# Two-tensor VectorE forms and a finer start in a fused attention and mixture-of-experts kernel

## The edit

Several VectorE operations with one tensor operand become operations with two, the second a broadcast column. All masks of batch 0 go to VectorE: four pairs of heads in the setup, four pairs in turn 0. The mask row has two buffers. There are eight band transfers of two heads. The split of the first weights (1168 columns) runs in two parts, and the setup's query rounds run in another order, both token tiles of the first half of the columns first; the setup's other steps on VectorE are reordered, and the first step of turn 0 takes a probability transpose first.

```diff
+HEAD_PARTS = [(0, 512), (512, HEAD)]
 # mask_row: [P, SW] -> [P, 2, SW], indexed by b % 2; bias_loaded: one semaphore per pair
-            for g in range(GROUPS):
-                band = bass.AP(rel_dram.tensor, 4 * g * REL, [[1, P], [REL, 4], [1, S]])
+            for g in range(PAIRS):
+                band = bass.AP(rel_dram.tensor, 2 * g * REL, [[1, P], [REL, 2], [1, S]])
...
+            return (r // 2, r % 2) if b != -1 else (r % 2, r // 2)    # q_part: tile, half
 # TensorE, setup
+            pe.wait_ge(head_lo, 2)
+            q_round(2, -1, first)
+            q_round(3, -1, first)
             hidden_transposes(1)
-            q_round(2, -1, first)
+            kv_round(-1, first)
             pe.wait_ge(net_dve, HT1_COPIED)
             nc.tensor.matmul(bank_pv[0:HEADS, 0:S], mat("w2m"), hT, start=True, stop=True).then_inc(net_pe, 1)
-            q_round(3, -1, first)
-            kv_round(-1, first)
 # ScalarE, setup
-            nc.scalar.activation(w_hi[:, 0:HEAD], stage_head, ACT.Copy).then_inc(head_hi, 1)
+            for a, b in HEAD_PARTS:
+                nc.scalar.activation(w_hi[:, a:b], stage_head[:, a:b], ACT.Copy).then_inc(head_hi, 1)
 # TensorE and ScalarE, turn 0, h == 0: p_transposes(0, 0) and copy_pt(0, 0) come first
 # GpSimd, setup
-            for g in range(2):
+            for g in range(GROUPS):
                 normalise_q(g, -1, first)
-            for h in range(HALF, HEADS):
-                if h % 4 == 0:
-                    pool.wait_ge(bias_loaded[h // 4], 16)
-                batch_mask(h, -1, 1 + HALF if h == HALF else 1)
-                if h in (HALF + 1, HALF + 3):
-                    normalise_q(2 + (h - HALF) // 2, -1, first)
 # VectorE; output_scale and the bias network's scaling as normalise_x
             def take_mask(b):
-                wait(dve, batch_bias, (b + 1) * HEADS)
-                V.tensor_scalar(mask_row[:, SB1:SB1 + S], mask_u8[:, b + 1, :], -BIG, BIG, ALU.mult, ALU.add)
-                V.tensor_scalar(mask_row[:, SB0:SB0 + P], mask_u8[:, b + 1, 0:P], -BIG, BIG, ALU.mult,
-                                ALU.add).then_inc(mask_ready, 1)
+                wait(dve, batch_bias, (b - 1) * HEADS)
+                mask = mask_row[:, (b + 1) % 2, :]
+                for at, w in ((SB1, S), (SB0, P)):
+                    i = V.scalar_tensor_tensor(out=mask[:, at:at + w], in0=mask_u8[:, b + 1, 0:w], scalar=-BIG,
+                                               in1=big[:].broadcast_to([P, w]), op0=ALU.mult, op1=ALU.add)
+                i.then_inc(mask_ready, 1)
+            def first_masks(p):
+                dve.wait_ge(bias_loaded[p], 16)
+                for h in (2 * p, 2 * p + 1):
+                    mask_bias(V, h, 0).then_inc(first_bias, 1)
             def normalise_x(b):
-                    i = V.tensor_scalar(xn[:, t, :], x_sb[:, n, :], x_mv[:, n, 0:1], x_rstd[:, bass.ds(n, 1)],
-                                        ALU.subtract, ALU.mult)
+                    i = V.scalar_tensor_tensor(out=xn[:, t, :], in0=x_sb[:, n, :], scalar=x_mv[:, n, 0:1],
+                                               in1=x_rstd[:, n:n + 1].broadcast_to([P, D]),
+                                               op0=ALU.subtract, op1=ALU.mult)
 # normalise_k
-                    i = V.tensor_scalar(kn[:, t, :].rearrange("p (c d) -> p c d", c=2),
+                    i = V.tensor_tensor(kn[:, t, :].rearrange("p (c d) -> p c d", c=2),
...
 # route_begin: the logits are scaled straight from PSUM into both tiles, one chained step less
 # VectorE, turn 0: at h in (0, 2, 4, 6) first_masks(4 + h // 2); normalise_x(0), shift_values(0) now in the setup
 # VectorE, setup, after the second layer of the bias network (take_mask(-1) now inside that layer)
+            sum_squares(1, -1)
+            sum_squares(2, -1)
             dve.wait_ge(net_pe, HW2)
             V.tensor_scalar(rel[:, 0:S], bank_pv[0:HEADS, 0:S], col("b2", HEADS), -1.0, ALU.add,
                             ALU.mult).then_inc(rel_ready, 1)
...
-            dve.wait_ge(head_lo, 1)
-            for g in range(2):
-                dve.wait_ge(bias_loaded[g], 16)
-                for h in range(4 * g, 4 * g + 4):
-                    mask_bias(V, h).then_inc(half_bias, 1)
-                    if h == 5:
-                        score_min(0, 0)
-                        score_min(1, 0)
+            normalise_x(0)
+            dve.wait_ge(head_lo, 2)
+            first_masks(0)
+            first_masks(1)
+            score_min(0, 0)
+            score_min(1, 0)
+            first_masks(2)
             score_min(2, 0)
             score_min(3, 0)
+            first_masks(3)
```

More of the change, by code:

```diff
@@ L84 @@
 LAST_STEPS = 3
-ROUTE_STEPS = 8
+ROUTE_STEPS = 14
 def offsets(parts):
@@ L145, in __init__, with start @@
         self.eng, self.sem, self.per = eng, sem, per
-    def start(self, b):
-        self.b, self.k = b, 0
+    def start(self, b, k=0):
+        self.b, self.k = b, k
     def link(self, ins):
@@ L153, in link, with end @@
         self.eng.wait_ge(self.sem, self.b * self.per + self.k)
-    def end(self):
-        assert self.k == self.per, (self.k, self.per)
+    def end(self, k=None):
+        assert self.k == (self.per if k is None else k), (self.k, self.per)
 def build(nc, x_in, mask_in, split_in, down_in, rows_in, krows_in, cols_in, mats_in, sel_dram, rel_dram, out):
@@ L183, in build @@
         mask_u8 = sb("mask_u8", [P, B, S], U8)
-        mask_row, idle = sb("mask_row", [P, SW]), sb("idle", [P, HEADS + 2])
+        mask_row, idle = sb("mask_row", [P, 2, SW]), sb("idle", [P, HEADS + 2])
         x_stat, x_mv = sb("x_stat", [P, B * T, 6]), sb("x_mv", [P, B * T, 2])
         x_var, x_rstd = sb("x_var", [P, B * T]), sb("x_rstd", [P, B * T])
-        minus_half = sb("minus_half", [P, B * T])
+        minus_half, big = sb("minus_half", [P, B * T]), sb("big", [P, 1])
         kscale = sb("kscale", [P, 1])
@@ L274, in build, with mask_bias, q_part @@
         sel_in = probT[0:E].rearrange("p a s -> p (a s)")[:, 0:E // 2 * P]
-        def mask_bias(engine, h):
-            engine.tensor_tensor(bias_b[:, h, SB1:SB1 + S + 1], bias_all[:, h, :], mask_row[:, SB1:SB1 + S + 1], ALU.add)
+        def mask_bias(engine, h, b):
+            mask = mask_row[:, b % 2, :]
+            engine.tensor_tensor(bias_b[:, h, SB1:SB1 + S + 1], bias_all[:, h, :], mask[:, SB1:SB1 + S + 1], ALU.add)
             return engine.tensor_tensor(bias_b[:, h, SB0:SB0 + P + 1], bias_all[:, h, P:S + 1],
-                                        mask_row[:, SB0:SB0 + P + 1], ALU.add)
+                                        mask[:, SB0:SB0 + P + 1], ALU.add)
+        def q_part(r, b):
+            return (r // 2, r % 2) if b != -1 else (r % 2, r // 2)
         ld_small, ld_mats, ld_krows, ld_x0, ld_x = (sem(n) for n in ("ld_small", "ld_mats", "ld_krows", "ld_x0", "ld_x"))
@@ L288, in build @@
         rel_stored, out_stored = sem("rel_stored"), sem("out_stored")
-        bias_loaded = [sem(f"bias_loaded{g}") for g in range(GROUPS)]
+        bias_loaded = [sem(f"bias_loaded{g}") for g in range(PAIRS)]
         hi_split, lo_split = sem("hi_split"), sem("lo_split")
@@ L293, in build @@
         net_pe, net_act, net_dve, rel_ready = sem("net_pe"), sem("net_act"), sem("net_dve"), sem("rel_ready")
-        set_pe, set_act, set_dve = sem("set_pe"), sem("set_act"), sem("set_dve")
+        set_pe, set_act, set_dve, set_big = sem("set_pe"), sem("set_act"), sem("set_dve"), sem("set_big")
         steps_norm, steps_route, steps_last = (sem(n) for n in ("steps_norm", "steps_route", "steps_last"))
@@ L304, in build @@
         kn_ready, val_ready = sem("kn_ready"), sem("val_ready")
-        batch_bias, mask_ready, half_bias = sem("batch_bias"), sem("mask_ready"), sem("half_bias")
+        batch_bias, mask_ready, first_bias = sem("batch_bias"), sem("mask_ready"), sem("first_bias")
         s_full, s_read, p_ready = sem("s_full"), sem("s_read"), sem("p_ready")
@@ L369, in _ @@
             sp.wait_ge(rel_stored, 16)
-            for g in range(GROUPS):
-                band = bass.AP(rel_dram.tensor, 4 * g * REL, [[1, P], [REL, 4], [1, S]])
-                sp.dma_start(bias_all[:, 4 * g:4 * g + 4, 0:S], band).then_inc(bias_loaded[g], 16)
+            for g in range(PAIRS):
+                band = bass.AP(rel_dram.tensor, 2 * g * REL, [[1, P], [REL, 2], [1, S]])
+                sp.dma_start(bias_all[:, 2 * g:2 * g + 2, 0:S], band).then_inc(bias_loaded[g], 16)
             sp.dma_start(down[:], down_in).then_inc(ld_down, 16)
@@ L482, in q_round @@
                     take_m(f"Q{r}", b, has)
-                t, c = r // 2, r % 2 * 512
+                t, c = q_part(r, b)
+                c *= 512
                 split3(dst[:], xnT_hi[:, t * P:(t + 1) * P], xnT_lo[:, t * P:(t + 1) * P],
@@ L595, in turn @@
                 for h in range(HEADS):
+                    if att and h == 0 and b == 0:
+                        p_transposes(0, 0)
                     if att and h == 0:
```

(117 more changed lines are left out.)

## The computation

```python
xn = ln(x, g_norm)
q = l2norm((xn @ Wq).reshape(b, n, 16, 64).transpose(0, 2, 1, 3)) * q_scale
k, v = split(xn @ Wkv)                     # one null key and value in front
k = l2norm(k) * k_scale
sim = einsum("bhid,bjd->bhij", q, k) * 8 + rel_pos_bias(n)   # h = silu(ln(..)) twice, then @ w2
sim = where(causal & mask, sim, -big)
x = x + moe0(ln(softmax(sim) @ v @ Wout, g_out))   # 8 experts, top 2, and a shared one
x = x + layer1(x)                                  # 8 experts, top 2, a shared one, then a layer norm
```

## Baseline

| what | value |
|---|---|
| median of 3 runs | 611.15 us (608.7 to 611.37) |
| the profiled execution's own time | 604.27 us |
| its span in the profile | 602.2 us |
| busy: TensorE, VectorE | 526.3 us (87%), 417.2 us (69%) |
| busy: ScalarE, GpSimd | 318.4 us (53%), 272.7 us (45%) |
| chain of waits | TensorE 54%, VectorE 18%, issue 10%, ScalarE 6%, GpSimd 6%, DMA 4% |
| TensorE busy, tenths in 40 slices | 2578678999999999999999999999998979988975 |
| GpSimd busy, the same | 2596999453650826263643566172636220202000 |

### One profiled run, no edit

The page is one execution under the profiler, slowest core; times in us unless marked ns, Lnnn a source line. Parts: engine busy times, 40 slices in busy tenths (PEclk is TensorE's granted clock), DMA queues, the critical chain, the costliest instruction groups (busy, mean ns, idle before and its releaser), DMA issues.

```text
span 602.2 us, 12662 instructions
## 1 busy us (share of the span) xinstructions
PE 526.3 (87%) x4084; PEld 436.8 (73%) x4084; DVE 417.2 (69%) x1723; ACT 318.4 (53%) x1010; POOL 272.7 (45%) x373
## 2 busy tenths in 40 slices
PE   2578678999999999999999999998999979988975
PEld 1345445788878878888788887886888767877975
DVE  4873734696558976797769856887668665765765
ACT  2357675556555574556555656566455645541211
POOL 2596999453650826263643566172636220202000
PEclk9859788999989999999999999999999999999898
DMA  7440430100001020101010010102010201010000
GB/s 197 136 180 8 121 89 20 37 1 23 15 2 37 2 45 1 38 1 46 2 36 2 14 33 1 37 2 46 1 38 1 46 1 37 2 36 10 0 10 10
DMA packets 26497, 20.51 MB, mean 34 GB/s; under 512 B 1448, under 2 KB 24504, under 8 KB 26304
## 3 DMA queue, kind: packets, MB, share of 16 engines
q1 hardware_dynamic: 26432, 19.71, 12.6%
HBM read 18.50 MB, written 1.20 MB: 33 GB/s over the span
## 4 chain that ended last, share of the span: by engine, by line
PE 54%; DVE 18%; issue 10%; ACT 6%; POOL 6%; DMA 4%; SPq 0%; DVEq 0%; POOLq 0%; ACTq 0%
PE bank_d L544 8%; PE bank_s L425 7%; PE bank_m L466 5%; PE bank_pv L449 4%; PE bank_g L400 4%; DVE hid L1246 3%; PE bank_g L402 2%; ACT act_g L828 2%; PE bank_g L401 2%; PE bank_d L573 2%; POOL bias_b L279 2%; DVE acc L1269 2%; DVE prob L1089 2%; DMA hid<-in_split 2%; PE bank_u L400 2%
## 5 line engine op out<-in xcount | busy, mean ns | idle before, releaser
L809 ACT ACTIVATE prob<-prob,s_min 128x129 f32<-128x129 f32 (+1 forms) x256 | 114.3, 451 | 46.0 <-DVE s_min L1089 45.9
L1089 DVE CUSTOM_DVE_ANT_0 prob<-bank_s,bias_b 128x129 f32<-128x129 f32 (+1 forms) x256 | 80.7, 353 | 16.5 <-issue 16.3
L279 POOL TENSOR_TENSOR bias_b<-bias_all,mask_row 128x257 f32<-128x257 f32 x120 | 84.4, 703 | 14.7 <-DVE mask_row L1132 12.5
L818 ACT ACTIVATE probT<-bank_pt 128x384 f32<-128x384 f32 x128 | 62.1, 485 | 37.5 <-PE bank_pt L437 37.4
L544 PE MATMUL bank_d<-down,hid 128*128 128x128 f32 x576 | 77.2, 277 | 2.2 <-DVE acc L1269 1.6
L425 PE MATMUL bank_s<-kT,qT 64*128 64x129 f32 (+1 forms) x512 | 63.8, 370 | 16.7 <-DVE s_min L1089 15.6
L983 POOL TENSOR_TENSOR oT<-oT,r_rep 128x1024 f32<-128x1024 f32 x16 | 38.1, 2384 | 80.8 <-DMA r_rep<-bias_by_distance 79.4
L544 PEld LDWEIGHTS bank_d<-down,hid 128*128 128x128 f32 x576 | 70.0, 192 | 4.3 <-DVE acc L1269 4.2
L976 POOL TENSOR_TENSOR qn<-q_raw,rn 128x512 f32<-128x512 f32 x32 | 33.4, 1044 | 86.5 <-DVE rn L1069 86.5
L828 ACT ACTIVATE act_g<-bank_g 128x512 f32<-128x512 f32 x72 | 42.3, 588 | 55.5 <-PE bank_g L402 55.5
L1246 DVE SCALAR_TENSOR_TENSOR hid<-act_g,bank_g 128x512 f32<-128x512 f32 x72 | 49.0, 681 | 30.8 <-ACT act_g L828 29.9
(11 more groups left out here) (223 smaller groups left out, 1376.8 us busy)
## 6 DMA issues: line engine op xcount, KB each, us to landing
r_rep<-bias_by_distance SPq DMA_DIRECT2D x32, 256.0 KB, 4.3
hid<-in_split SPq DMA_DIRECT2D x9, 295.0 KB, 2.9
bias_all<-bias_by_distance SPq DMA_DIRECT2D x4, 512.0 KB, 5.8
down<-in_down SPq DMA_DIRECT2D x1, 1984.0 KB, 11.3
out<-norm SPq DMA_DIRECT2D x8, 128.0 KB, 4.0
x_sb<-in_x SPq DMA_DIRECT2D x1, 768.0 KB, 8.6
bias_b<-in_split SPq DMA_DIRECT2D x1, 584.0 KB, 6.1
oT<-in_rows SPq DMA_DIRECT2D x1, 384.0 KB, 6.7
```

The costliest lines, as they stand in the source:

```text
L279: engine.tensor_tensor(bias_b[:, h, SB1:SB1 + S + 1], bias_all[:, h, :], mask_row[:, SB1:SB1 + S + 1], ALU.add)
L809: i = nc.scalar.activation(p[:, at:at + w], p[:, at:at + w], ACT.Exp, scale=-1.0, bias=s_min[:, n % PROBS, t:t + 1], accum_out=s_sum[:, t, ...
L818: nc.scalar.activation(probT[:, h % 4, :], bank_pt[:, 0:3 * P], ACT.Copy).then_inc(pt_copied, 1)
L1089: i = V.tensor_tensor_reduce(out=prob[:, n % PROBS, at:at + w], in0=bank_s[h % 2][:, at:at + w], in1=bias_b[:, h, at:at + w], scale=1.0, s ...
```

## A guess before measuring

It took TensorE as busy 90% or more from batch 1, with gaps in the setup and batch 0. Terms of 3.5 and about 3 us, together 6.5 off 611.15, gave 604.5 us, range 598.5 to 609.5.

## On the chip

The edit saved 1.5% of the run time.

The changed kernel took 600.75 us (median of 4 runs, 599.38 to 602.44), the kernel before, beside it on the same chip, 609.92 us: a ratio of 0.985, 95% interval 0.981 to 0.989, so about 9 us faster. The execution profiled after the change took 599.78 us, with a span of 598.0 us. The one profiled before was a quick one of its kind (604.27 us), so the two traces differ by only 4.2 us of span. Medians here are of all runs; the ratios leave out runs in which the granted clock was disturbed.

The account below looks back on a forecast made before the run.

Parts of the forecast that it names:

- 3.5 us in the setup and batch 0: Setup and batch 0: GpSimd's first weight piece, at 57.17 us, moves along with the earlier scores; 3.5 us taken.
- 3 us in the later turns: Seven later turns that still prepare a batch: x, k, mask row and y lose stalls, about 3 us in all.
- forms with two tensor operands take away VectorE's standing still beside GpSimd: VectorE: single-tensor forms that stand still while GpSimd works are removed; x takes 0.60 and 1.84 us, k 2.17 us.
- 1.2 and 1.5 us off VectorE's queue: Normalisations of x and k, ahead of batch 0's score of head 4: about 1.2 and 1.5 us less on VectorE.
- head 4's score 2 to 4 us earlier: Batch 0: head 4's score, at 41.25 us before, comes 2 to 4 us earlier.
- GpSimd's masks of batch 1 would start earlier and collide with VectorE's masks of batch 0: Batch 0: large mask halves cost 1.26 for 0.42 us, scores come 3 us later, about 614 us; slower given 0.07.
- where the forecast had four: Batch 0: four of VectorE's eight added masks fall before head 4's score and can eat half of what is won.
- The band loads, which the same fear had later too: Setup: band loads released later by two sums now ahead of them, 0.67 us each; part of the 614 us case.
- 0.4 us each: Seven later turns: stalls of 1 to 1.5 us each, mostly hidden by TensorE, so 0.4 us a turn.

## Looking back

### Why the forecast was right, and where its reasons failed

The forecast of 604.5 us, faster, with a range of 598.5 to 609.5 held: 600.75 us. The way there was in part luck. Of its two terms, 3.5 us in the setup and batch 0 and 3 us in the later turns, the first did not show and the second, in the two traces compared, is more than twice as large; the two errors pull opposite ways.

The main cause that the runs show is an instruction that the forecast did not name. In the middle turns VectorE copied the second router's 16 columns of candidates between two SBUF tiles, and that copy stood until GpSimd had finished scaling the attention output, up to 2.35 us, on the path that sets the turn. The changed kernel reads the logits from PSUM instead, in 0.17 us or less. That step alone, in the kernel before, brought it to 603.52 us against 609.45 (ratio 0.990, 0.983 to 0.996). The whole change without it took 605.6 us (ratio 0.992, 0.987 to 0.997). So, by the middles of these intervals, it is worth between about half and two thirds of the gain of 1.5%; the intervals overlap. The rest seems to come with the other changed forms, since all the forms with the old setup had a ratio of 0.986 (0.978 to 0.994); their shares were not measured one by one.

Point by point:

- The forecast held that forms with two tensor operands take away VectorE's standing still beside GpSimd. This step failed. The same copy as a two-tensor form between SBUF tiles waited 1.67 us for GpSimd and the kernel took 609.12 us against 610.14 (ratio 0.999). What helped was the operand's place: with one input in PSUM the candidates took 0.16 us in the middle of a GpSimd scaling of 2.40 us. The Trainium skill, SBUF — State Buffer, section Who interferes with whom, says that a VectorE instruction with two SBUF inputs contends with a GpSimd instruction that reads SBUF, and one with a single SBUF input outside the 2-port modes does not; these durations agree. The chained step that went with the copy is not told apart from this by the time, but undisturbed turns put it at some 1 us in all (an estimate from 0.14 us in each of seven turns). The wait also moved in part rather than went: in the changed kernel the router's next instruction with two SBUF inputs stood 0.90 us in one turn.
- The forecast took 1.2 and 1.5 us off VectorE's queue by faster normalisations of x and k, and so head 4's score 2 to 4 us earlier. The normalisations took 1.19 instead of 1.84 and 1.34 instead of 2.17 us, and the mask row and scaling inside the bias network took 2.9 us and delayed its result. The score stood at 42.52 us with the new setup, at 41.82 and 41.83 us in two kernels that kept all or nearly all of it, and with the old setup, in five traces, at 41.25, 43.04, 43.38, 43.89 and 46.01 us. A gain of 1.5 us on average is well within that spread, and all the forms with the old setup had nearly the ratio of the whole change. So a small gain in the setup is neither shown nor excluded.
- The forecast feared that GpSimd's masks of batch 1 would start earlier and collide with VectorE's masks of batch 0, a way by which the time would be about 614 us. They began at 43.84 us, not earlier than the 42.61 us of before, since their mask row is still built in turn 0. So VectorE's masks ahead of head 4's score ran undisturbed (0.41 us for the large half), and two of the eight added ones lay there, where the forecast had four. Later ones took up to 0.96 us beside GpSimd's. The band loads, which the same fear had later too, were indeed released 3.3 us later (23.17 against 19.86 us), but head 4's score moved by only 1.3 us in this pair.
- The forecast put the gain in the later turns at 0.4 us each, from stalls in x, k, the mask row and y. The term was mis-sized: from turn 1 to turn 8 the turns fell from 449.9 to 443.6 us, 6.3 us or 0.9 us a turn, half of it the copy's waits. The four named operations hardly had a part in the waits: in these turns k fell from 0.92 to 0.71 us, x stayed at 0.34, y rose from 0.39 to 0.43, the mask row's two pieces from 0.29 and 0.22 to 0.42 and 0.29.
- The longest wait of VectorE beside GpSimd that is left stood in no step of the forecast: in turn 0, at 86.27 us, the two normalisations of x took 4.96 us while GpSimd's masks and weight pieces ran back to back. In its one-tensor form the same pair took 5.32 us in a second trace of the kernel before, so the form does not cure it either. It seems to cost little: from head 4's score to the first addition of the null output the kernel before took 59.8 us without this wait (0.97 us for the pair), and 59.8 us with it (5.14 us) when only the second router's candidates were changed.

Open is which of the other forms shorten an undisturbed turn, 64.5 us in the changed kernel against 64.84 before: it was 64.7 with the second router's candidates changed alone, 64.6 to 64.7 with everything but them, and 64.5 with all the forms and the old setup. So it is not the setup, and the second router's candidates are about 0.14 us of it; k, the first router's chained step that fell away, or both may be the rest. They were not tried apart.

### What to carry to other kernels

Where VectorE shares a stretch with long GpSimd operations, look for VectorE instructions whose duration changes from turn to turn, and set their ends beside the ends of GpSimd's. If the data still lies in PSUM, read it there a second time rather than copy it between SBUF tiles; a two-tensor form between SBUF tiles alone saved nothing here. Then look for the next instruction with two SBUF inputs, which may take over part of the wait. A duration in one trace of a setup is worth little when a second trace of the same program moves it by nearly 5 us.

### What the runs showed of the hardware that was not expected

A turn can lose more than VectorE's wait. In the changed kernel with only the copy put back, TensorE was busy for only 0.91 of 4 us behind a copy of 2.37 us, and then the granted clock fell to 0.57 over 4 us. That turn, which had lost clock once before the copy too, lasted 69.6 us instead of 64.6. The wait alone did not bring the drop each time: behind a copy of 2.35 us the kernel before kept its clock, and the turn lasted 66.46 us instead of 64.83. A clock drop without any long copy made a turn of the kernel before 66.37 us long.

GpSimd's hold did not stop every VectorE instruction: in the kernel before with only the second router's candidates changed, the search for the eight largest of the candidates, one SBUF input, took 0.17 us at 351.40 us, inside the scaling; the comparison of two SBUF tiles behind it waited 0.67 us over its usual 0.17.
